# One audio tower kernel on one core: order of a software pipeline, width of the rotations, routing per row tile, entry of the feed-forward, layout of the value columns

## What was changed

- Body order: VectorE and GpSimd take the sums and probabilities of the first two groups ahead of the first rotation; TensorE takes `output` between the projections and the values last, and the output projection waits for its columns of y one row tile at a time. The router's residual, input, transposes and logits go behind the rotations, into the output projection and to PSUM banks 4 and 5.
- Rotations: two VectorE instructions of 128x768 in place of four of 128x384 per pair.
- Last block: residual, square, scale, transpose and logits per row tile; the scattered row is cut in two tensors, the 256 columns that the experts read first and the rest (id, weight, residual) later.
- Entry of the feed-forward: the wait for the rows read back from HBM and the two padding memsets go from ahead of block 0 to behind its last chunk. The weight pieces are converted one tile earlier.
- The value columns are permuted on the host in the second attention too, so that both attentions use one copy form and the zeroing of v_spread between them goes away.

```diff
--- before.py
+++ after.py
@@ -169,11 +169,15 @@
 def order(pairs):
-    first = [("rope", 0), ("sum", 0), ("weigh", 0), ("sum", 1), ("weigh", 1), ("rope", 1)]
+    first = [("sum", 0), ("weigh", 0), ("sum", 1), ("weigh", 1)]
     second = [("sum", 2), ("weigh", 2), ("sum", 3), ("weigh", 3)]
-    if pairs <= 2:
-        return [s for s in first if s[0] != "rope" or s[1] < pairs] + [("turn", 0), ("turn", 1)] + second + [("turn", 2), ("turn", 3)]
-    return first + second + [("rope", 2), ("turn", 0), ("turn", 1), ("rope", 3), ("turn", 2), ("turn", 3), ("rope", 4)]
+    turn = [("turn", q) for q in range(4)]
+    rope = [("rope", p) for p in range(pairs)]
+    if pairs == 0:
+        return first + turn[0:2] + second + turn[2:]
+    if pairs == 2:
+        return first + rope[0:1] + turn[0:2] + second + rope[1:] + turn[2:]
+    return first + rope[0:1] + turn[0:2] + rope[1:2] + second + rope[2:3] + turn[2:] + rope[3:]
...
         slotS = slotSf.bitcast(I32)
-        xs_d = nc.dram_tensor("xs", [NSLOT + TOK, ROW], F32).ap()
+        xs_d = nc.dram_tensor("xs", [NSLOT + TOK, DIM], F32).ap()
+        rest_d = nc.dram_tensor("xs_rest", [NSLOT + TOK, ROW - DIM], F32).ap()
...
             return ps[:, 6 + (s + 1) // 2, (s // 2) * DIM:(s // 2 + 1) * DIM]
-        SPLIT_AT = 3
+        SPLIT_AT = 2
         PARTS = ((0, NTILE - 3), (NTILE - 3, NTILE))
...
@@ -518,11 +524,12 @@
             sp.wait_ge(MO["scattered"], 16 * NTILE)
             for q in range(2):
                 load_slots(q, q)
+            sp.wait_ge(MO["xs_in"][0], 16)
+            sp.wait_ge(MO["rest_ready"], 1)
+            sp.dma_start(out[0:TOK, :].rearrange("(t p) f -> p t f", p=P), res).then_inc(rest_out, 16)
+            sp.wait_ge(MO["rest_scattered"], 16 * NTILE)
             for q in range(2):
                 load_rest(q, q)
-
-            sp.wait_ge(MO["rest_ready"], 2)
-            sp.dma_start(out[0:TOK, :].rearrange("(t p) f -> p t f", p=P), res).then_inc(rest_out, 16)
             def load_next(e, g, q, more=True):
                 if more:
...
@@ -619,7 +626,7 @@
             def rope(i, p):
                 pool.wait_ge(AT["t_ready"], turns(i) + p + 1)
-                for half, (op, a, b) in enumerate(((ALU.subtract, 0, 1), (ALU.add, 2, 3))):
+                for half, (op, a, b) in enumerate(((ALU.subtract, 0, 3), (ALU.add, 1, 2))):
                     if i < NBLK:
                         dst = by_batch(rawC[:, 2 * p + half, :])
                     else:
@@ -646,16 +653,32 @@
                         rope(i + 1, step[1])
                     if step[0] == "weigh":
                         weigh(i, step[1])
-                if i == NBLK - 1:
-                    pool.wait_ge(AT["y_ps"], 4 * NBLK)
-                    nc.gpsimd.memset(vC, 0.0).then_inc(AT["zero_ready"], 1)
-            rstd_moe(NBLK - 1)
-            for part, (first, last) in enumerate(PARTS):
-                pool.wait_ge(MO["rest_ready"], part + 1)
-
-                pool.wait_ge(MO["slot_ready"], part + 1)
+
+            def rstd_tile(t):
+                pool.wait_ge(MO["sq_tile"], t + 1)
+                ch.link(nc.gpsimd.tensor_tensor(ssM[:, t:t + 1], ssM[:, t:t + 1], const[:, C_EPS2:C_EPS2 + 1], ALU.add))
+                nc.gpsimd.tensor_tensor(r3M[:, t:t + 1], ssM[:, t:t + 1], const[:, C_HALF:C_HALF + 1], ALU.pow).then_inc(MO["rstd_tile"], 1)
+
+            def scatter(first, last):
                 for t in range(first, last):
-                    pool.indirect_dma_start(xs_d, bass.IndirectOffsetOnAxis(ap=slotS[:, t:t + 1], axis=0), rows[:, t, :], None).then_inc(MO["scattered"], 16)
+                    pool.indirect_dma_start(xs_d, bass.IndirectOffsetOnAxis(ap=slotS[:, t:t + 1], axis=0), rows[:, t, 0:DIM],
+                                            None).then_inc(MO["scattered"], 16)
+
+            pool.wait_ge(MO["xf_ready"], NBLK - 1)
+            pool.wait_ge(MO["slot_ready"], 1)
+            scatter(0, 1)
+            rstd_tile(0)
+            rstd_tile(1)
+            scatter(1, 2)
+            rstd_tile(2)
+            scatter(2, PARTS[0][1])
+            pool.wait_ge(MO["xf_tile"], 3)
+            pool.wait_ge(MO["slot_ready"], 2)
+            scatter(*PARTS[1])
+            pool.wait_ge(MO["rest_ready"], 1)
+            for t in range(NTILE):
+                pool.indirect_dma_start(rest_d, bass.IndirectOffsetOnAxis(ap=slotS[:, t:t + 1], axis=0), rows[:, t, DIM:ROW],
+                                        None).then_inc(MO["rest_scattered"], 16)
             pool.wait_ge(rest_out, 16)
             def idle_step():
...
@@ -812,10 +835,6 @@
                         ins = v.scalar_tensor_tensor(low[:, c], x_ps[:, c], vecs[:, 16 + c:17 + c], high[:, c].bitcast(F32),
                                                      ALU.mult, ALU.subtract)
                     ins.then_inc(AT["x_ready"], 1)
-
-            dve.wait_ge(h_in, 64)
-            for x in (xC_hi, xC_lo):
-                v.memset(x[:, :, :, NPATCH:].bitcast(F32), 0.0)
             def feed(i):
                 for c in range(NCH):
@@ -855,6 +874,10 @@
                     v.memset(kC.rearrange("p h (b n) -> p h b n", n=32)[:, :, :, NPATCH:], 0.0)
                     v.memset(pC[:, :, :, NPATCH:], 0.0).then_inc(AT["pad_ready"], 1)
                     x_low(0)
+                if i == 0:
+                    dve.wait_ge(h_in, 64)
+                    for x in (xC_hi, xC_lo):
+                        v.memset(x[:, :, :, NPATCH:].bitcast(F32), 0.0)
                 dve.wait_ge(FB["down_ps"], (i + 1) * NCH)
                 v.tensor_tensor(hR[:, moved(i), :], hR[:, moved(i), :], flat(4), ALU.add).then_inc(FB["h_ready"], 1)
...
-                cos = bc(const[:, cos0:cos0 + NPATCH], 1, BB)
-                sin = bc(const[:, sin0:sin0 + NPATCH], 1, BB)
+                cos, sin = (const[:, at:at + NPATCH].unsqueeze(1).unsqueeze(1).to_broadcast([P, 2, BB, NPATCH]) for at in (cos0, sin0))
                 dve.wait_ge(AT["proj_ps"], turns(i) + p + 1)
                 at_least(dve, AT["qk_pool"], turns(i) + p - 1)
                 bank = pair_bank(pairs(i), p)
-                first, second = (by_batch(ps[:, bank + h, 0:BLK]) for h in range(2))
-                for k, (src, tab) in enumerate(((first, cos), (second, sin), (second, cos), (first, sin))):
-                    ins = v.tensor_tensor(by_batch(tC[:, (turns(i) + p) % 2, k, :]), src, tab, ALU.mult)
+                both = lambda t: t.rearrange("p h (b n) -> p h b n", n=NPATCH)
+                for k, tab in enumerate((cos, sin)):
+                    ins = v.tensor_tensor(both(tC[:, (turns(i) + p) % 2, 2 * k:2 * k + 2, :]), both(ps[:, bank:bank + 2, 0:BLK]), tab, ALU.mult)
                 ins.then_inc(AT["t_ready"], 1)
             def spread_k(i):
...
@@ -910,7 +932,7 @@
                     if n == 1 and 0 < i <= NBLK:
                         dve.wait_ge(AT["h_ready"], i)
                         stats_rows("E", i - 1, mvE)
-                if i > NBLK:
+                if not nxt:
                     moe_rest(i - NBLK - 1)
                     moe_input(i - NBLK - 1)
                 for what, n in order(pairs(i + 1)):
@@ -920,6 +942,9 @@
                         total(i, n)
                     elif what == "turn":
                         turn_back(i, n)
+                if i > NBLK and nxt:
+                    moe_rest(i - NBLK - 1)
+                    moe_input(i - NBLK - 1)
                 if nxt:
                     spread_k(i + 1)
                 if 0 < i <= NBLK:
@@ -932,12 +957,9 @@
                     dve.wait_ge(empty_out, 48)
                     v.tensor_scalar(rows[:, :, ID].bitcast(I32), const[:, C_DUMP:C_DUMP + NTILE], float(-NSLOT), None, ALU.add)
                 if i > NBLK:
-                    moe_logits(i - NBLK - 1)
+                    moe_logits(i - NBLK - 1, 4 if nxt else 0)
                 if not nxt:
-                    pick(0)
-                    cap(0)
-                    weights(0)
-                    keep(0)
+                    return
                 dve.wait_ge(AT["o_ps"], i + 1)
                 base, m = (hR, i) if i < NBLK else (xnR, i - NBLK)
                 v.tensor_tensor(base[:, moved(m), :], base[:, moved(m), :], flat(0), ALU.add).then_inc(AT["h_ready"], 1)
...
+            FIRST = NTILE - 3
+
+            def residual_tile(t):
+                dve.wait_ge(MO["o_tile"], t + 1)
+                v.tensor_tensor(xnR[:, FIRST + t, :], xnR[:, FIRST + t, :], ps[:, t, 0:DIM], ALU.add).then_inc(MO["h_tile"], 1)
+
+            def input_tile(t):
+                dve.wait_ge(MO["rstd_tile"], t + 1)
+                v.scalar_tensor_tensor(xf[:, FIRST + t, :], xnR[:, FIRST + t, :], r3M[:, t:t + 1], grow[:], ALU.mult,
+                                       ALU.mult).then_inc(MO["xf_tile"], 1)
+
+            def split_up(e, q):
+                dve.wait_ge(MO["up_hi_ready"], e + 1)
```

(178 more changed lines are left out.)

12 lines of the change are left out of this document (2 added, 10 removed).

## The computation

```python
h = einsum(patches(x), W) + b + pos_embed                 # token embedding
h = h + attend(layernorm(h), across the 64 sequences)     # attention of a patch position
h = h + W_out(silu(x @ W_in.T) masked by a tree of decisions)   # feed-forward, 8 trees of 255 nodes
h = h + attention16x16(layernorm(h))                      # 16 heads of 16, causal, rotary
x = layernorm(h); x2 = rmsnorm(x, g1)
q, k, v = rotary(x2 @ wq), rotary(x2 @ wk), x2 @ wv       # 16 query heads of 64, 4 key and value heads
x = x + softmax(q @ k.T / 8, causal) @ v @ wo
xf = rmsnorm(x, g2); logits = xf @ router_w + router_b
vals, idx = top_k(logits, 2); scores = softmax(vals)
# capacity per expert, one expert per row, y = gelu((xf @ w2) * (xf @ w1)) @ w3
out = h + x + sum_k scores_k * (y or xf)
```

## Where the time went without the edit

| | before |
|---|---|
| time, median of 3 runs | 753.27 us |
| time of the profiled execution | 754.95 us |
| its span | 753.2 us |
| TensorE matmuls busy | 640.9 us (85%) |
| VectorE busy | 479.2 us (64%) |
| ScalarE busy | 327.8 us (44%) |
| GpSimd busy | 277.9 us (37%) |
| mean granted TensorE clock | 0.944 |
| chain that ended last, by engine | PE 61%, DVE 19%, POOL 5%, ACT 5%, issue 4%, DMA 3% |

### Profiler output for the unedited kernel

One profiled execution on the slowest core, in us unless ns is written; L12 is line 12 of the kernel. 1 busy time (PEld: TensorE's weight loads), 2 busy tenths in 40 slices (PEclk: granted clock), 3 DMA queues, 4 the chain that ended last, 5 costly groups with the idle time before them and its releaser, 6 DMA issues.

```text
span 753.2 us, 11612 instructions
## 1 busy us (share of the span) xinstructions
PE 640.9 (85%) x4427; PEld 610.5 (81%) x4427; DVE 479.2 (64%) x1020; ACT 327.8 (44%) x709; POOL 277.9 (37%) x333
## 2 busy tenths in 40 slices
PE   4899973999999989899888989798897626899994
PEld 4898862999999988788787888798897515899994
DVE  5577762738575757598696783928636551767772
ACT  4355431536353535845632515062242203667561
POOL 0114552536463660251346160611502160144345
PEclk9999995899999998999999999999997956999998
DMA  8254316920000000200100000000300038245631
GB/s 276 93 161 144 110 49 206 269 17 1 0 2 1 1 0 1 85 1 1 57 1 1 2 1 1 1 1 0 140 1 1 15 140 286 83 177 178 256 92 63
DMA packets 30661, 54.91 MB, mean 73 GB/s; under 512 B 5680, under 2 KB 22832, under 8 KB 29328
## 3 DMA queue, kind: packets, MB, share of 16 engines
q1 hardware_dynamic: 28224, 46.71, 20.0%
q0 software_dynamic: 2384, 7.49, 2.7%
HBM read 38.43 MB, written 15.77 MB: 72 GB/s over the span
## 4 chain that ended last, share of the span: by engine, by line
PE 61%; DVE 19%; POOL 5%; ACT 5%; issue 4%; DMA 3%; SPq 1%; ACTq 0%; POOLq 0%
PE ps L1362 12%; PE ps L1363 12%; PE ps L1364 12%; PE ps L1525 8%; PE ps L1559 6%; DVE t_rope L874 6%; PE ps L1509 5%; DVE work_a L749 1%; DVE soft_small L898 1%; DVE s_att L890 1%; POOL wff_lo L566 1%; PE ps L1594 1%; DVE soft_small L893 1%; DMA x_raw<-in_x 1%; DVE s_att L903 1%
## 5 line engine op out<-in xcount | busy, mean ns | idle before, releaser
L596 POOL TENSOR_TENSOR a_lo<-work_b,a_hi 128x384 fp32r<-128x384 f32 x64 | 70.8, 1115 | 74.8 <-ACT a_hi L1173 74.6
L1362 PE MATMUL ps<-wtok_hi,xa_hi 128*128 128x256 f32 x192 | 60.0, 312 | 10.9 <-DVE xa_lo L706 8.5
L1509 PEld LDWEIGHTS ps<-q_att,k_spread 128*128 128x128 f32 x512 | 66.2, 202 | 1.4
L1180 ACT ACTIVATE work_b<-ps,vecs 128x384 f32<-128x384 f32 x64 | 37.2, 581 | 69.0 <-DVE work_b L838 28.3
L1509 PE MATMUL ps<-q_att,k_spread 128*128 128x96 f32 x512 | 65.2, 284 | 0.0
L1525 PE MATMUL ps<-s_att,v_spread 128*128 128x96 f32 x512 | 61.7, 283 | 2.5 <-DVE s_att L903 2.5
L1525 PEld LDWEIGHTS ps<-s_att,v_spread 128*128 128x128 f32 x512 | 60.9, 200 | 3.0 <-issue 3.0
L844 DVE TENSOR_TENSOR work_b<-work_b 128x384 f32<-128x384 f32 x60 | 39.0, 652 | 31.3 <-ACT work_b L1180 31.3
L1362 PE MATMUL ps<-wff_hi,a_hi 128*128 128x256 f32 x192 | 54.6, 284 | 2.8 <-POOL a_lo L596 2.8
L1364 PE MATMUL ps<-wtok_hi,xa_lo 128*128 128x256 f32 x192 | 55.0, 287 | 0.0
L1363 PE MATMUL ps<-wtok_lo,xa_hi 128*128 128x256 f32 x192 | 55.0, 286 | 0.0
(11 more groups left out here) (244 smaller groups left out, 1899.6 us busy)
## 6 DMA issues: line engine op xcount, KB each, us to landing
xs<-zero_row SPq DMA_DIRECT2D x2, 3072.0 KB, 23.7
x_raw<-in_x SPq DMA_DIRECT2D x11, 512.0 KB, 3.7
w_even<-in_wexp SPq DMA_DIRECT2D x4, 1024.0 KB, 6.6
w_even<-in_wexp SPq DMA_DIRECT2D x8, 512.0 KB, 5.4
w_odd<-in_wexp SPq DMA_DIRECT2D x4, 1024.0 KB, 6.5
rest_rows<-xs SPq DMA_DIRECT2D x8, 387.0 KB, 3.6
xs_rows<-xs SPq DMA_DIRECT2D x8, 384.0 KB, 4.1
wtok_raw<-in_wtok SPq DMA_DIRECT2D x4, 512.0 KB, 5.9
```

Source lines behind the costliest of these rows:

```text
L596: nc.gpsimd.tensor_tensor(al[:, c % 4, :], accB[:, c % 4, :], ah[:, c % 4, :].bitcast(F32), ALU.subtract).then_inc(FB["lo_ready"], 1)
L1180: a_.activation(actB[:, c % 4, :], ps[:, c % 4, 0:BLK], ACT.Silu, bias=vecs[:, c:c + 1]).then_inc(FB["a_ready"], 1)
L1362: mm(dst, w[0], x[0], start=first, stop=False, skip_group_check=mixed)
L1509: ins = mm(dst, kC[:, half, b * P:(b + 1) * P], qC[:, half, b * 96:(b + 1) * 96], start=False, stop=b % 4 == 3 and half == 1, skip_group_c ...
```

## Expected

The prediction took TensorE's waits to bound the kernel where the change acts. Savings of 7.5 + 1.5 + 4.1 + 8 + 10.4 + 7.5 = 39 us gave 715 us, 8 times in 10 between 706 and 727.

## Measured

Run time went down by 3.2%.

The changed kernel takes 730.35 us (median of 4 runs, 728.88 to 732.13) against 753.51 us for the kernel before on the same chip (752.6 to 754.91). The ratio is 0.968, 95% interval 0.9656 to 0.9704: 3.2% faster. That is 23.2 us of the 38 that were forecast, and outside the range given. The profiled spans are 728.9 and 753.2 us.

A forecast was written before the change was run, and what follows sets the result against it.

The forecast's parts named there:

- Bodies 0 to 2: First three attention bodies: the same order in the main, giving 1.5 us together.
- Body 3: Body 3 of the attention: saves 4.1 us by the same new order as bodies 5 and 6.
- Body 4: Body 4: saves 8 us; the 3.52 us zeroing had delayed ScalarE's values and the body's transposes by 2 to 3.5 us.
- Bodies 5 and 6: Output halves and projections fill TensorE's waits; the body takes 41.5 us, 5.2 us saved in each.
- The entry: Feed-forward's start: moving VectorE's wait for rows that only the end of block 0 needs frees 7.5 us.
- The routing: At the end: one-row-tile serial step, logits 4.7 us earlier, last three scatters no longer waiting, 2.8 us more; 7.5 us.
- The wide rotations: Within body 5's new layout: a rotation takes 1.75 us instead of 1.86.
- The way to slower: GpSimd's 12 more scatters (16.6 us) hold expert loads; with 6 us slow clock and half the body gains, 756 us; slower 0.03.

## Afterwards

### Why the prediction was wrong

The main cause of the measured 23.2 us is that TensorE's waits were filled or taken away; its matmuls are busy as long as before (641.3 against 640.9 us). The gains have four places. With TensorE's old order in bodies 3 to 6 alone the changed kernel took 738.75 us against 730.35, so that order is worth 8.4 us. With the wait for the read-back rows put back ahead of the feed-forward it took 735.62 us: 5.3 us. The routing per row tile gave 9.3 us from the last residual to the first expert's transposes (31.1 us before, 21.8 after, read from the traces), less 1.4 us that body 7 lost; of it, keeping the weights' low parts and the residuals away from the last scatters is worth 3.3 us (733.68 us without). The new value layout, put alone into the kernel before, took 1.7 us off (ratio 0.9977, interval 0.3 to 3.2 us). Against these stands one loss that a run shows: the two sums ahead of the first rotation cost 4.0 us on balance (726.34 us with the rotation in front). That the four gains add up to 23.3 us is luck: they come from different kernels, partly from times and partly from traces, and leave out this loss, another gain in body 4 and a loss in the experts.

The direction and these places were foreseen. The sum, 39 us, was 16 more than the 23.2 of the times and 15 more than the 24.3 of the traces. Term by term, read from the traces:

- **Bodies 0 to 2, "the same order in the main and give 1.5 together": this step failed in kind.** They lost 2.6 us on balance (8.0 us of lead at their start, 5.4 at their end). TensorE's order is the same there, but VectorE's is not: the change puts two sums (1.4 us) ahead of the first rotation, and TensorE's wait for it grew from 0.96 to 3.59 us in body 1. Behind it the granted clock was 0.50 for 5.3 us, and each three matmuls of the values took 0.64 in place of 0.36 us. With the rotation put back in front in all bodies, the kernel took 726.34 us, 4.0 less, and bodies 1 and 2 were 1.8 and 1.6 us shorter. For bodies 0 to 2 the forecast counted neither the wait nor the clock; for body 5 it counted the wait. No run holds the wait and changes only the clock. By the trace of body 1, 2.0 of its 2.75 us are slower matmuls and 0.7 is idle time. Five traces of this code put the body at 32.1 to 33.3 us, against 30.4 before.
- **Body 3, 4.1 us forecast, 0.25 measured.** The same wait (2.32 us) was followed by 3.70 us at a clock of 0.55 for the third projection, which takes 2.1 us at the full clock. With the rotation in front the body was 0.9 us shorter, and TensorE's old order made it only 0.4 us longer. Two smaller parts lay ahead and behind: the scores phase was 0.8 us longer, as body 4's input rows now queue behind ScalarE's last copies, and VectorE came 0.7 us late to the residual, because its spreading of the keys and its normalisation stand ahead of it. These do not account for all of the missing 3.9 us; the rest stays open.
- **Body 4, 8 us forecast, 4.9 measured.** 2.6 us of it is the zeroing of v_spread, by the run with the new layout alone; the forecast had 2 to 3.5 us of the 8 for what that zeroing delayed. The other 2.3 us fall short of the 4.5 to 6 left for the new order. With the rotation in front the body was 0.9 us shorter, so the wait of 2.38 us and the clock behind it are part of what is missing; the rest is not accounted for.
- **Bodies 5 and 6, 5.2 us each forecast, 4.0 measured.** The mechanism is right: with TensorE's old order each body took 45.97 in place of 42.68 us. The size was off because the forecast's 41.5 us held less work than there is: TensorE is busy 41.60 of 42.68 us and has one wait of 1.08 us. The output halves and the projections took 13.5 us for 13.0, the values 2.9 for 2.6, and the output projection with the router's part 12.6 for 12.4. Another 0.2 is a slip in the sum, whose own terms give 41.7.
- **The entry, 7.5 us forecast.** It gave 6.9 us at VectorE's first compare, 6.0 at its second and 5.3 in the run's time. The first logits took 2.3 us where about 2 were taken. At the second compare VectorE waits 1.84 in place of 0.92 us, since twelve matmuls at about the half clock, which ran during the long wait before, now stand ahead of the product that it needs. The last 0.7 us is not accounted for.
- **The routing, 7.5 us forecast, 7.9 measured** (9.3 less the 1.4 of body 7). The logits came 4.9 us earlier (4.7 forecast). The last three scatters gained 5.0, not 2.8: 2.1 from not waiting, and 2.9 because the first of them no longer runs beside the subtraction for the weights' low parts. Against this, from the first load of the experts' rows to their transposes it took 4.64 us in place of 3.49. Twelve more scatters are on their way then; that they are the reason is not shown. Body 7 lost 1.4 us: beside the subtraction tile 0's scatter took 2.61 us, the scale, input and transpose of tile 0 came late, and the transpose stands in the middle of the last output projection. With the subtraction moved away that scatter took 1.09 us and body 7 was 1.3 us shorter.
- **The experts, nothing forecast, 2.1 us lost.** The first is 0.9 us longer (28.8 against 27.9 us, clock 0.78 against 0.81), and the last store takes 0.9 us more to land. It belongs to the change: from the first transpose to the end it is 128.1 to 129.0 us in the six traces of the changed kernel and its variants, and 126.6 and 126.2 in the two that have the old routing. Which part of the change does it is open.
- **The wide rotations** were counted as part of bodies 5 and 6 (1.75 for 1.86 us). With four narrow multiplications in their place the changed kernel took 729.34 us: no effect that can be measured.

The way to slower that was named, the queue of GpSimd's twelve more scatters, did not come true: they were issued from 594.42 to 609.29 us, 1.26 us apart and not 1.38, and TensorE waited for none of the loads issued at 612 to 617 us.

On the half clock, the Trainium skill, page "TensorE: Matmul & The Clock Gate", Part 1, says that a gate lets through half or all of the clock's pulses by how busy the array has been of late. This case agrees with both levels: 0.50 over 323.9 to 329.2 us, 1.00 in body 5 of the changed kernel.

### What to carry to other kernels

When an engine's order is changed to fill the critical engine's many short waits, check what single wait is left and what runs behind it. Here four waits of 0.6 to 1.9 us in a body went with a clock of 1.00, and one wait of 2.1 to 3.6 us was in nearly all cases followed by a half-clock stretch, which made the matmuls behind it 1.6 us longer in body 3 and 2.4 us in body 1. The producer's instruction that this engine waits for first goes ahead of anything that only a later step needs, where that wait is long: in bodies 5 and 6, where it was 1.1 us, the rotation in front made the body 0.9 us longer. When the busy engine is at 41.6 of 42.7 us, most of the next gain must come from its work, not from order.

### What the runs showed of the hardware

In the traces of the changed kernel and its five variants TensorE waited 2.1 to 3.7 us for a first rotation 21 times. Behind 20 of these waits the granted clock fell to its lower level for a stretch: its mean over the next 6 us was 0.52 to 0.74, and one projection behind 2.32 us took 3.70 in place of 2.1 us. Behind one, of 2.32 us as well, it stayed at 1.00 (body 4 of the kernel with TensorE's old order). So the length of the wait alone does not settle it. Waits of 1.87, 0.92, 0.93 and 0.64 us within body 5 of the kernel before went with a clock of 1.00.

A scatter that GpSimd issues takes 0.96 us by itself. Four that ran beside VectorE's subtractions of SBUF tensors (128x2048, 128x1024 or both in a row) took 3.89, 3.37, 2.61 and 1.46 us, and each ended 0.8 to 1.0 us after the last subtraction did (618.68 against 617.85, 595.08 against 594.24, 574.80 against 573.83, 578.26 against 577.34). The Trainium skill, page "SBUF — State Buffer", section "SBUF: two separate sides", says that GpSimd and VectorE share a pair of SBUF ports under an exclusive lock, that a VectorE instruction with two SBUF inputs takes part in it against a GpSimd instruction that reads SBUF, and that the descriptors of a DMA issued from GpSimd are held up while GpSimd is locked out. The four scatters agree with a lock, and the run that moved the subtraction moved the long scatter with it; the runs show the delay and not the port.
